# An embedding table gathered instead of looked up in four of eight groups, identity products at TensorE's start, and two layers moved in the last group

### What is the reference?

```python
# B = 2048 samples, D = 128, 26 tables of 128 columns: seven of 1000 rows,
# eleven of 1250, seven of 12500, one of 125000
e = jnp.stack([tbl_0[ids[:, 0]], ..., tbl_25[ids[:, 25]]], axis=1)
combined = jnp.concatenate([dense[:, None, :], e], axis=1)       # 27 nodes
inter = jnp.einsum('bnd,bmd->bnm', combined, combined)[:, TRIU_I, TRIU_J]  # 351 pairs
h = jnp.concatenate([dense, inter, dense], axis=1)               # 607 columns
h = jnp.maximum(h @ W_top1 + b_top1, 0.0)                        # 512
h = jnp.maximum(h @ W_top2 + b_top2, 0.0)                        # 256
y = h @ W_top3                                                   # 1
```

### What was edited?

The last of the ten one-hot tables (table 3, 1250 rows, ten slices) is gathered for groups 3 to 6 and looked up as before for groups 0, 1, 2 and 7. In tiles 6 to 13 the gather has a fifth unit, of one table, with a ring slot and a transpose of its own. TensorE runs 14 products of the identity with itself before its first lookup, and VectorE makes eight one-hot slices of the first table, where it made four, ahead of that table's low part. In the last group the second half of layer 2 and layer 3 of job 6 come ahead of the last tile's rows and products, on TensorE and on ScalarE.

```diff
+LOOKED_UP = (0, 1, 2, 7)
+WARM = 14
...
+def tables_of(group):
+    return NO if group in LOOKED_UP else NO - 1
...
+UNITS = [(tile, q) for tile in range(TILES) for q in range(TGROUPS + (tile // 2 not in LOOKED_UP))]
+UNIT_TABLES = [4 if q < TGROUPS else 1 for _, q in UNITS]
+
+LOOKUPS = [(0, u) for u in range(NO)] + [(group, u) for group in range(2, GROUPS) for u in range(tables_of(group))]
...
+        def rows_due(k):
+
+            return 16 * sum(UNIT_TABLES[k % RING:k + 1:RING])
...
-            for tile in range(TILES):
-                if tile < 2:
+            for k, (tile, q) in enumerate(UNITS):
+                if tile < 2 and q == 0:
                     pool.wait_ge((first_index_landed, index_landed)[tile], 16)
...
+                if k in (4, 8):
+                    pool.wait_ge(lo_ready, lo_through(k // 2 - 1))
+                if k >= RING:
+                    pool.wait_ge(rows_turned, k - RING + 1)
+                for i in range(UNIT_TABLES[k]):
+                    n = 4 * q + i
+                    nc.gpsimd.indirect_dma_start(
+                        rows[:, k % RING, i, :], None, tables[(GATHERED + ONE_HOT[NO - 1:])[n]],
+                        bass.IndirectOffsetOnAxis(ap=index[:, tile * (NG + 1) + n:tile * (NG + 1) + n + 1], axis=0),
+                    ).then_inc(rows_landed[k % RING], 16)
...
             def turn_rows(tile, q):
-                k = tile * TGROUPS + q
-                pe.wait_ge(rows_landed[k % RING], (k // RING + 1) * 16 * 4)
+                k = UNITS.index((tile, q))
+                pe.wait_ge(rows_landed[k % RING], rows_due(k))
                 if k >= 2:
                     pe.wait_ge(rows_copied, k - 1)
-                for i in range(4):
+                for i in range(UNIT_TABLES[k]):
...
             pe.wait_ge(ident_ready, 1)
+            for _ in range(WARM):
+                nc.tensor.matmul(rows_ps[0][:, 0:P], ident[:], ident[:], start=True, stop=True)
...
                 def ahead(u):
-                    if not (group == 1 and u < EARLY):
+                    if u < tables_of(group + 1) and not (group == 1 and u < EARLY):
                         lookup(group + 1, u)
+
+                def fifth(tile):
+                    if (tile, TGROUPS) in UNITS:
+                        turn_rows(tile, TGROUPS)
...
                     turn_rows(even, 3)
+                    fifth(even)
                     ahead(4)
...
                 ahead(6)
+                fifth(odd)
                 gram(odd, 0, 0)
...
             gram(even, 1, 1)
+            layer2(0, job)
             turn_rows(odd, 0)
             turn_rows(odd, 1)
-            layer2(0, job)
+            layer2(1, job)
             turn_rows(odd, 2)
             turn_rows(odd, 3)
+            layer3(job)
             gram(odd, 0, 0)
-            layer2(1, job)
             gram(odd, 0, 1)
-            layer3(job)
...
+                elif q == TGROUPS:
+                    nc.scalar.copy(features[:, s:s + TILE, at + SIDES - 1:at + SIDES], turned[:, :, 0:1]).then_inc(rows_copied, 1)
...
+            relu2(0, job)
             copy_rows(odd, 0)
             copy_rows(odd, 1)
-            relu2(0, job)
+            relu2(1, job)
             copy_rows(odd, 2)
             copy_rows(odd, 3)
-            relu2(1, job)
+            copy_y(job)
             copy_products(odd, 0)
-            copy_y(job)
...
             for u in range(NO):
-                for c in range(4):
+                early = 4 if u else 8
+                for c in range(early):
                     make_one_hot(0, u, c)
```

More of the change, by code:

```diff
@@ L61, with units_through @@
 N1, N2 = H1 // P, H2 // P
+def tables_of(group):
[3 more added lines that the diff above has]
+LOOKUPS = [(0, u) for u in range(NO)] + [(group, u) for group in range(2, GROUPS) for u in range(tables_of(group))]
+def units_through(tile):
+    return sum(t <= tile for t, _ in UNITS)
 STEPS = {"pairs": 0, "layer1": ZSLICES, "layer2": ZSLICES + N1, "layer3": ZSLICES + N1 + N2}
@@ L91, in build @@
         one = sb("one", [P, 1])
-        index = sb("index", [P, TILES * NG], I32)
+        index = sb("index", [P, TILES * (NG + 1)], I32)
         w1d = sb("w1d", [P, H1])
@@ L199, in table_at, with slices_through, lookups_through @@
         def table_at(group, u):
-            return u if group < 2 else (group - 1) * NO + u
+            return u if group < 2 else LOOKUPS.index((group, u))
+        def slices_through(k):
+            return sum(slices[u] for _, u in LOOKUPS[:k + 1])
         def slice_at(group, u, c):
-            return first_slice[u] + c if group < 2 else (group - 1) * NSLICES + first_slice[u] + c
-        def slices_through(k):
-            return k // NO * NSLICES + first_slice[k % NO + 1]
+            return slices_through(table_at(group, u)) - slices[u] + c
+        def lookups_through(group):
+            return table_at(group, tables_of(group) - 1) + 1
+        def rows_due(k):
+            return 16 * sum(UNIT_TABLES[k % RING:k + 1:RING])
         by_scalar = [first_slice[u] + c for u in range(NO) for c in range(slices[u] - SCALAR_SLICES[u], slices[u])]
@@ L244, in load_ids @@
                         sp.wait_ge(scalar_one_hot_ready, scalar_through(slices_through(ids_holder(last)) - 1))
-                ids = ids_wide[k, :] if k < NO else ids_rows[k // NO - 1, k % NO, :]
+                group, u = LOOKUPS[k]
+                ids = ids_wide[k, :] if k < NO else ids_rows[group - 2, u, :]
                 sp.dma_start(ids_of(k), ids.partition_broadcast(P)).then_inc(ids_landed[k % IDS_RING], 16)
@@ L270, in store_y @@
                              ).then_inc(y_stored, 16)
-            sp.dma_start(index[:, 0:NG], ids_cols[:, 0:NG]).then_inc(first_index_landed, 16)
+            sp.dma_start(index[:, 0:NG + 1], ids_cols[:, 0:NG + 1]).then_inc(first_index_landed, 16)
             for u in range(NO):
@@ L278, in _ @@
                 if u == 0:
-                    sp.dma_start(index[:, NG:], ids_cols[:, NG:]).then_inc(index_landed, 16)
+                    sp.dma_start(index[:, NG + 1:], ids_cols[:, NG + 1:]).then_inc(index_landed, 16)
                 if u < 3:
@@ L299, in _ @@
                 if group < LAST:
-                    for u in range(EARLY if group == 1 else 0, NO):
+                    for u in range(EARLY if group == 1 else 0, tables_of(group + 1)):
                         load_ids(table_at(group + 1, u))
@@ L318, in _ @@
                                     pattern=[[-1, P]], channel_multiplier=1).then_inc(ident_ready, 1)
-            for tile in range(TILES):
-                if tile < 2:
+            for k, (tile, q) in enumerate(UNITS):
+                if tile < 2 and q == 0:
                     pool.wait_ge((first_index_landed, index_landed)[tile], 16)
-                for q in range(TGROUPS):
-                    k = tile * TGROUPS + q
[L324 to L327, removed]
-                    for i in range(4):
[L329 to L333, removed]
+                if k in (4, 8):
[8 more added lines that the diff above has]
+                    ).then_inc(rows_landed[k % RING], 16)
         @block.tensor
@@ L369, in gram @@
                 if r == 0 and half == 0:
-                    pe.wait_ge(rows_copied, (tile + 1) * TGROUPS)
+                    pe.wait_ge(rows_copied, units_through(tile))
                     pe.wait_ge(dense_copied, tile + 1)
                     if tile % 2 == 0:
-                        pe.wait_ge(lookup_copied, table_at(tile // 2, NO - 1) + 1)
+                        pe.wait_ge(lookup_copied, lookups_through(tile // 2))
                 if half == 0 and tile == 0:
@@ L557, in _ @@
             gram(odd, 1, 0)
-            pe.wait_ge(lookup_copied, table_at(LAST, NO - 1) + 1)
+            pe.wait_ge(lookup_copied, lookups_through(LAST))
             pe.wait_ge(w1z_landed, GROUPS * 16 * ZSLICES)
@@ L608, in copy_rows @@
             def copy_rows(tile, q):
-                k, s = tile * TGROUPS + q, tile % 2 * TILE
+                k, s, at = UNITS.index((tile, q)), tile % 2 * TILE, tile // 2 % 2 * NODES
                 act.wait_ge(rows_turned, k + 1)
@@ L613, in copy_rows @@
                     nc.scalar.copy(features[:, s:s + TILE, SIDES + 1 + 4 * q:SIDES + 5 + 4 * q], turned).then_inc(rows_copied, 1)
+                elif q == TGROUPS:
+                    nc.scalar.copy(features[:, s:s + TILE, at + SIDES - 1:at + SIDES], turned[:, :, 0:1]).then_inc(rows_copied, 1)
                 else:
-                    at = tile // 2 % 2 * NODES
                     nc.scalar.copy(features[:, s:s + TILE, NODES - 1:NODES], turned[:, :, 0:1])
@@ L705, in ahead, with fifth @@
                 def ahead(u):
-                    if not (group == 1 and u < EARLY):
+                    if u < tables_of(group + 1) and not (group == 1 and u < EARLY):
                         copy_lookup(group + 1, u)
+                def fifth(tile):
+                    if (tile, TGROUPS) in UNITS:
+                        copy_rows(tile, TGROUPS)
```

(10 more changed lines are left out.)

### Where does the old version spend its time?

How to read it: one execution, slowest core, us unless ns; L and a number is a source line. 1 busy time by engine, 2 the same in 40 slices (tenths; PEclk the granted TensorE clock), 3 DMA queues, 4 the chain that set the end, 5 groups by cost and what they waited for, 6 DMA issues and landing times.

```text
span 375.2 us, 14305 instructions
## 1 busy us (share of the span) xinstructions
PE 353.5 (94%) x6068; PEld 308.9 (82%) x6068; DVE 259.1 (69%) x1052; ACT 174.7 (47%) x328; POOL 250.3 (67%) x264
## 2 busy tenths in 40 slices
PE   0999897979999999999999999999999999999897
PEld 0776786868889989899888988899888998888786
DVE  3998995772849949598577967499395984740330
ACT  2599894262523544244522535236443444235443
POOL 3788787777777777777777777777777777740000
PEclk9999999999999999999999999999999999999999
DMA  7999942262265223462263522652244522510200
GB/s 190 263 243 232 286 125 59 54 179 64 59 170 156 65 59 111 119 163 58 53 175 83 140 55 56 171 153 68 58 112 117 164 58 55 147 37 3 80 4 0
DMA packets 25451, 41.69 MB, mean 111 GB/s; under 512 B 6346, under 2 KB 15698, under 8 KB 25388
## 3 DMA queue, kind: packets, MB, share of 16 engines
q1 hardware_dynamic: 17052, 23.73, 23.6%
q0 software_dynamic: 8192, 16.79, 17.5%
q10 hardware_dynamic: 144, 0.26, 0.5%
HBM read 40.75 MB, written 0.01 MB: 109 GB/s over the span
## 4 chain that ended last, share of the span: by engine, by line
PE 87%; DMA 5%; ACT 4%; DVE 2%; issue 1%; SPq 0%; ACTq 0%; DVEq 0%
PE lookup_ps L354 41%; PE gram_ps L381 12%; PE tower_ps L413 9%; PE rows_ps L365 7%; PE tower_ps L421 7%; PE tower_ps L411 4%; DMA ids_all<-in_ids_wide 3%; PE tower_ps L428 2%; DMA rows<-in_tbl 2%; DVE one_hot L839 2%; PE tower_ps L397 1%; ACT features L606 1%; ACT one_hot L668 1%; PE lookup_ps L548 1%; ACT one_hot L672 0%
## 5 line engine op out<-in xcount | busy, mean ns | idle before, releaser
L330 POOL DMA_INDIRECT rows<-in_tbl,index x256 | 249.5, 975 | 82.1 <-issue 76.8
L839 DVE TENSOR_SCALAR one_hot<-ids_all,row_number 125x256 fp32r<-125x256 int32 (+1 forms) x587 | 192.9, 399 | 40.8 <-PE lookup_ps L354 34.1
L354 PE MATMUL lookup_ps<-one_hot,part_hi 125*128 125x256 f32 (+1 forms) x602 | 167.9, 312 | 13.7 <-DVE part_lo L828 11.4
L354 PE MATMUL lookup_ps<-one_hot,part_lo 125*128 125x256 f32 (+1 forms) x602 | 161.0, 300 | 0.0
L354 PEld LDWEIGHTS lookup_ps<-one_hot,part_hi 125*128 125x128 f32 x602 | 115.4, 192 | 24.4 <-issue 11.2
L354 PEld LDWEIGHTS lookup_ps<-one_hot,part_lo 125*128 125x128 f32 x602 | 115.7, 192 | 3.5
L850 DVE STREAM_TRANSPOSE work<-work 128x32 f32<-128x32 f32 x416 | 54.2, 193 | 63.0 <-ACT work L631 62.5
L606 ACT COPY features<-lookup_ps 128x256 f32<-128x256 f32 x60 | 39.5, 670 | 75.0 <-PE lookup_ps L354 74.9
L381 PEld LDWEIGHTS gram_ps<-features 128*26 128x26 f32 x4096 | 43.1, 103 | 20.4 <-issue 13.1
L381 PE MATMUL gram_ps<-features 128*26 128x26 f32 x4096 | 51.8, 191 | 3.9 <-ACT features L604 1.4
L413 PE MATMUL tower_ps<-work,w1z 105*128 105x256 f32 (+1 forms) x168 | 41.0, 379 | 0.0
(11 more groups left out here) (64 smaller groups left out, 152.6 us busy)
## 6 DMA issues: line engine op xcount, KB each, us to landing
ids_all<-in_ids_rows SPq DMA_DIRECT2D x60, 128.0 KB, 3.5
rows<-in_tbl,index POOLq DMA_INDIRECT x256
ids_all<-in_ids_wide SPq DMA_DIRECT2D x9, 256.0 KB, 10.3
w1z<-in_w SPq DMA_DIRECT2D x8, 252.0 KB
w1z<-in_w SPq DMA_DIRECT2D x8, 240.0 KB
rows<-in_tbl SPq DMA_DIRECT2D x4, 448.0 KB
w1z<-in_w SPq DMA_DIRECT2D x8, 210.0 KB
work<-in_tbl SPq DMA_DIRECT2D x2, 560.0 KB
```

Source lines behind the costliest of these rows:

```text
L330: nc.gpsimd.indirect_dma_start(rows[:, k % RING, i, :], None, tables[GATHERED[n]], bass.IndirectOffsetOnAxis(ap=index[:, tile * NG + n:til ...
L354: mm = nc.tensor.matmul(lookup_columns(k), part[:, c, :], one_hot_of(i), start=(c == 0 and part is part_hi[u]), stop=(c == slices[u] - 1 a ...
L839: nc.vector.tensor_scalar(one_hot_of(i), ids_of(k)[0:ROWS, :], row_number[0:ROWS, int(slices[u] != min(slices)), c:c + 1], None, ALU.is_eq ...
```

### What were the times without the change?

| what | value |
|---|---|
| median of 3 runs | 374.4 us (374.02 to 377.12) |
| the profiled execution | 377.05 us, its span 375.2 us |
| TensorE busy | 353.5 us, 94% of the span |
| VectorE busy | 259.1 us, 69% |
| ScalarE busy | 174.7 us, 47% |
| GpSimd busy | 250.3 us, 67% |
| granted TensorE clock | 1.00 |

### Faster or slower?

Run time went down by 1.3%.

The changed kernel took 371.87 us (median of 5 runs, 370.88 to 372.82), the kernel before 375.21 us beside it: 3.3 us less, a ratio of 0.9871 (95% interval 0.983 to 0.9911). In a later session with more runs it took 373.1 us against 376.57 us, a ratio of 0.9895 (0.9855 to 0.9936). The forecast was 365.0 us, so about a third of the expected gain came.

A forecast was written before the change was run, and what follows sets the result against it. TensorE was taken as the bound and GpSimd's gathers as the limit: terms summing to 11.4 us, less a 1 to 2 us wait for GpSimd, gave a gain of about 9.5 us, so 365.0 us, range 362.0 to 368.0.

The forecast's parts named there:

- TensorE bounds the kernel, so work taken from it is gained: TensorE, busy from about 60 us to the end: four lookups of the last table removed, 2.60 us each, 10.4 us gained.
- 1 us more from VectorE, which makes 40 one-hot slices fewer: VectorE held TensorE up in one stretch of 4.61 us for 15 slices; 40 slices fewer were credited 1 us.
- Eight single transposes cost 1.5 us: Added on TensorE with a wait around each; eight transposes together take 1.04 us, so 1.5 us was put for them.
- Layer 2's second half and layer 3, moved ahead of the last tile's pair products, give 1 us: At the end, they move ahead of the last rows and fill the 1.16 us wait for ScalarE: about 1 us gained.
- The identity products ahead of the first lookup give 0.5 us: At the start, they make TensorE fast earlier; only 0.5 us credited, as the chain goes through a 12.00 us ids transfer.
- GpSimd's gathers are the limit, and TensorE waits 1 to 2 us for the last rows: At the end, eight more gathers at 1.22 us land near 345 us; TensorE wants the rows at 344 us.

### Why was the prediction right in direction and wrong in size?

The forecast was a gain of 9.5 us, and 3.3 us came (3.5 us in a second session). The main cause of the outcome is a trade on TensorE. Four table lookups fewer save it 9.7 us in the traces. The eight extra transposes of gathered rows (a fifth unit of one table in each of eight tiles) give 4 us or more of that back, mostly because TensorE waits for ScalarE's copy of them. Pauses of TensorE, in which it stands without instructions, take another part, and the two other parts of the change add nothing that the runs can tell. The gather part alone took 373.4 us, the whole change 373.1 us, and the kernel before 376.57 us in the same session. With the eight extra units left out, and all else as changed, it took 367.38 us against 376.11 us.

Below, the start is the time up to the first transposes of tile 3's rows, the end is the time from those of tile 14, and the middle lies between them. "The start undone" is the changed kernel without the identity products and with VectorE's old order of the first slices.

- **TensorE bounds the kernel, so work taken from it is gained.** Right. The middle took 243.30 us in the kernel before and 233.62 us without the extra units: 9.7 us for four lookups that were put at 2.60 us each, 10.4 us together.
- **1 us more from VectorE, which makes 40 one-hot slices fewer.** Wrong. The 9.7 us are less than the lookups' own 10.4 us, so nothing came on top. The 4.61 us piece of VectorE on the chain that ended last was read as a delay, but TensorE had no wait for it, and a piece of 4.62 us is on the chain after the change too.
- **Eight single transposes cost 1.5 us.** This is the step that failed most inside the middle: the eight units cost 3.9 to 4.1 us against two kernels with the old start (237.56 and 237.76 us against 233.62), and 4.1 to 5.6 us if only tiles 6 to 13, which hold them, are compared. The forecast counted TensorE's own time and not the chain through ScalarE. In each of four odd tiles the pair products stand directly behind the transpose, and start 1.16 us after it, since ScalarE copies a finished lookup (0.66 us) first and the fifth unit (0.48 us) behind it. With layer 1's last quarter put into that gap the waits of 3.5 us went, tiles 6 to 13 took 169.88 us where they had taken 171.61 to 173.07 us, and the kernel took 369.65 us, 2.3 us less than its nearest kin in that session (371.96 us, the start undone), though the intervals of these two overlap.
- **Layer 2's second half and layer 3, moved ahead of the last tile's pair products, give 1 us.** Wrong. The wait for ScalarE that they were to fill did shrink, from 1.16 to 0.20 us. But the time did not: added alone to the kernel before, they made it 1.0 us slower (377.47 against 376.44 us). They take the long products from between the pair products, and TensorE then paused for 1.70 us in those, and the clock was granted at half for 3.4 us behind the pause, which cost 1.1 us more. In the seven profiles with the moved layers the end took 38.15 to 39.84 us, against 37.75 before (and 38.31 and 38.55 with the gather and the old order). Beside the gather neither a loss nor a gain is settled. The medians with the layers moved are lower, by 0.3 to 2.4 us (371.87 and 373.1 us against 374.23 and 373.4 us, and 371.96 against 373.4 us without the identity products), but mostly from different sessions, and the ends of the profiles do not show where that would come from.
- **The identity products ahead of the first lookup give 0.5 us.** About nothing: with the start undone 371.96 us, with it 371.87 us. That the first 40 us hang on transfers was a reason to credit little. The start varied from 91.33 to 95.80 us between profiles with the same code there, more than any gain in it.
- **GpSimd's gathers are the limit, and TensorE waits 1 to 2 us for the last rows.** Wrong for the changed kernel, as TensorE came later than forecast. The last gather began near the forecast (343.4 us, forecast 342). Its rows were forecast to land at 345 us and landed at 348.0 us; TensorE was to want them at 344 us, and transposed them from 348.42 us on, without a wait. The limit is near all the same: in the kernel with the copy hidden, the last gather started at 344.86 us, and TensorE stood idle for 0.58 us until its rows were there, at 349.67 us. In the other eight traces the last rows landed 2.4 to 3.3 us after their gather's start, in these two 4.6 and 4.8 us. The reported end of that gather was 345.81 us, 3.9 us before the transpose could start. The Trainium skill, "Perfetto Trace Analysis" (DMA Instruction — SWDGE (GPSIMD)), says that the reported end is that of the descriptors' generation and not of the movement. The trace agrees.

In sum the forecast took 11.4 us less 2 for GpSimd. The second profile of the changed kernel has 0.0 us at the start, 3.9 us gained in the middle (9.7 less 4 for the extra units, and another 1.7 us lost) and 0.7 us lost at the end, 3.2 us in all, near the medians' 3.3 and 3.5 us. The 1.7 us are only partly located: 0.9 of them lie between tile 13's and tile 14's rows (25.99 us there, 25.12 with the start undone), with small pauses. The first profile shows 6.1 us gained, nearly 3 us of it in a start that was quicker in that run. Beside the forecast's terms that is 0.7 us less for the lookups, 1 for VectorE, 2.5 for the extra units, 1.7 for the moved layers, 0.5 for the start and the 1.7 us partly located, against some 2 us of waiting for GpSimd that did not come: 6 us in all, and no single term makes up the miss.

What the pauses are can be read from the ten traces. TensorE stood idle for over 0.15 us, with no semaphore waited for, 31 times in them. Counting TensorE's recorded instructions (products, weight loads and its sequencer's own) from the start, 29 of the 31 pauses lie at multiples of 256 instructions from each other, within two: behind 706, 1474, 10,690, 11,458, 11,714 and 11,970 instructions, for instance. And each of the 29 ended 1.3 to 1.6 us after a packet of the instruction queue q8 had ended. The pages list 48 such packets and 0.79 MB, so 16 KB each, for some 12,000 instructions of TensorE: one packet brings about 256 instructions. With the moved layers alone on the kernel before, the pause at instruction 11,970 ended at 358.67 us, and the packet at 357.32 us. The 256 instructions up to there took 3.54 us, of which 1.70 us was the pause. The kernel before passes the same count at 358.98 us, 4.54 us after the border before it and 2.56 us after the packet, and does not pause: layers 2 and 3 stand among its pair products there. So TensorE ran short of instructions, where a block of 256 of them was short work. Why a packet comes when it does was not examined, nor was any kernel run to move a border on purpose. The other two pauses and the slow pair products with the copy hidden stand at no border, and their cause stays open.

The Trainium skill, "Runtime: NRT & Kernel Launch" (Instruction fetch mechanics), tells of such a refill in 16 KiB blocks of 256 instructions, and calls its cost mostly hidden. The places and the packets agree, and most borders, some 47 in a kernel, passed without such a pause. At 29 borders the cost was not hidden: in the last tiles of four kernels the pauses were 0.95, 1.19, 1.70 and 1.75 us.

### What carries over to other kernels?

Cost a small extra step by the chain through the engine that must copy its result, and not by its own length: one transpose of 0.12 us cost 1.1 us wherever its consumer stood right behind it (1.28 us in place of 0.21 from the last lookup product to the pair products). Before long work is moved out from between many short instructions to fill a wait, look at whether the engine's instructions arrive fast enough for the short ones alone: the wait went down by 1 us and a pause of 1.7 us came, at a border between blocks of 256 instructions. And where a kernel's runs differ by 5 us, compare stretches between fixed marks, and medians of one session, before a part of a change is given a value.

### What was not expected of the hardware?

In the first profile of the changed kernel the identity products, which were to have the clock up early, ended at 7.58 us and the first lookup product came at 9.41 us. The products then ran 0.23 us apart for a few and 0.43 us apart up to 13.4 us, as the granted clock fell to half, from 2.4 to 1.2 GHz. In the second profile, where less time lay between, it did not fall. It fell in four of the six profiles with the identity products, in which TensorE had stood idle for 1.83 to 2.30 us between them and the first lookup, and not in the two with 1.71 and 1.73 us. The windows (stretch, busy us of each engine with counts, granted clock, DMA share, GB/s), the first profile first:

```profile
10.00:12.00 2.00, 2.00 (x7) 1.59 (x6) 1.79 (x4) 1.04 (x1) 1.70 (x2) 0.59 1.08 277
12.00:14.00 2.00, 2.00 (x6) 1.57 (x6) 1.60 (x5) 0.07 (x1) 1.39 (x2) 0.56 1.02 276
```

```profile
10.00:12.00 2.00, 2.00 (x11) 1.60 (x10) 2.00 (x6) 0.98 (x1) 1.70 (x2) 1.00 1.06 264
12.00:14.00 2.00, 2.00 (x10) 1.67 (x9) 2.00 (x6) 0.07 (x1) 1.70 (x2) 1.00 1.07 262
```

In the kernel before, the products from 9.52 to 14.8 us were 0.43 us apart as well, though the page shows a granted clock of 1.00 there. So the distance between products tells the clock, and the granted clock in the records, before its first change, does not, at least here.
